# Latent attention beside a feed-forward: the values' products of the interleaved stage, four key blocks to a score step

**Profiler page.** How to read it: one execution, slowest core, us unless ns; L and a number is a source line. 1 busy time by engine, 2 the same in 40 slices (tenths; PEclk the granted TensorE clock), 3 DMA queues, 4 the chain that set the end, 5 groups by cost and what they waited for, 6 DMA issues and landing times.

```text
span 2624.9 us, 35868 instructions; the slowest of 8 cores (2576.0 to 2624.9 us)
## 1 busy us (share of the span) xinstructions
PE 2372.9 (90%) x11072; PEld 1077.2 (41%) x11072; DVE 1526.0 (58%) x2638; ACT 748.4 (29%) x1449; POOL 412.7 (16%) x635
## 2 busy tenths in 40 slices
PE   4956689798999999799998999989999999999998
PEld 1323344243444444344443444434444444444443
DVE  2466635787778884547774223348877777613344
ACT  3456611565556663003442000002212212200000
POOL 5655500000000001101111100001111111110000
PEclk9977799799999999999999999999999999999999
DMA  9778885699999999967999477668897666577667
GB/s 155 135 141 150 145 215 159 116 169 143 148 148 164 163 147 156 182 162 131 173 185 193 90 150 155 124 65 133 156 172 106 86 88 87 86 150 164 138 149 196
DMA packets 464938, 378.92 MB, mean 144 GB/s; under 512 B 334064, under 2 KB 362736, under 8 KB 462448
## 3 DMA queue, kind: packets, MB, share of 16 engines
q0 software_dynamic: 77424, 168.39, 43.7%
q1 hardware_dynamic: 387328, 208.24, 35.8%
HBM read 399.68 MB, written 65.01 MB: 177 GB/s over the span
## 4 chain that ended last, share of the span: by engine, by line
PE 68%; DMA 14%; DVE 5%; issue 5%; SPq 3%; ACT 2%; POOL 2%; DVEq 0%; ACTq 0%; POOLq 0%
PE SC L1140 8%; PE SA L1140 7%; PE SB L1140 6%; PE SD L1140 5%; PE SD L1079 5%; PE SD L1195 5%; PE SC L1195 5%; PE SA L1195 5%; PE SB L1195 5%; DMA PTo<-PGo 3%; DMA PTo<-P 3%; PE SC L1079 3%; PE SC L1005 2%; SPq L572 2%; PE SA L977 2%
## 5 line engine op out<-in xcount | busy, mean ns | idle before, releaser
L1519 DVE TENSOR_REDUCE nmx<-SA 128x1 f32<-128x1024 f32 (+7 forms) x171 | 188.6, 1103 | 58.0 <-PE SA L977 34.5
L1313 ACT ACTIVATE P<-SA,nmx 128x1024 bf16<-128x1024 f32 x128 | 142.9, 1116 | 164.3 <-DVE nmx L1519 162.0
L1519 DVE TENSOR_REDUCE nmx<-SB 128x1 f32<-128x384 f32 (+7 forms) x171 | 129.1, 755 | 63.5 <-PE SB L983 62.9
L1588 DVE TENSOR_SCALAR dw<-dw 128x2048 bf16<-128x2048 bf16 x40 | 27.3, 690 | 212.5 <-DMA dw<-wd 212.5
L1477 ACT COPY zt<-SA 128x512 f32<-128x512 f32 x8 | 4.7, 587 | 505.4 <-PE SA L1195 499.5
L1079 PE MATMUL SD<-yT,gw 128*128 128x512 f16 x512 | 130.4, 381 | 0.0
L1588 DVE TENSOR_SCALAR dwf<-dwf 128x2048 bf16<-128x2048 bf16 x43 | 29.5, 689 | 172.3 <-DMA dwf<-wd 149.9
L1140 PE MATMUL SA<-ys_m,a_0a 128*128 128x512 f16 x512 | 122.6, 383 | 7.7 <-DVE ys_m L1642 7.7
L1079 PE MATMUL SD<-yT,uw 128*128 128x512 f16 x512 | 128.6, 379 | 0.0
L884 POOL DMA_DIRECT2D a_0a<-wg x128 | 68.2, 534 | 379.1 <-PE SA L1140 168.0
L1140 PE MATMUL SA<-yT,a_0a 128*128 128x512 f16 x512 | 121.5, 380 | 0.6 <-DVE zt L1648 0.6
(11 more groups left out here) (283 smaller groups left out, 4730.4 us busy)
## 6 DMA issues: line engine op xcount, KB each, us to landing
a_0a<-wg POOLq DMA_DIRECT2D x128, 256.0 KB, 5.8
a_1a<-wu POOLq DMA_DIRECT2D x128, 256.0 KB, 5.9
dwf<-wd POOLq DMA_DIRECT2D x43, 512.0 KB, 7.2
dw<-wd POOLq DMA_DIRECT2D x40, 512.0 KB, 8.8
z_d<-zy SPq DMA_DIRECT2D x72, 256.0 KB, 4.3
rl<-z_d SPq DMA_DIRECT2D x72, 256.0 KB, 7.1
zy<-y_d SPq DMA_DIRECT2D x64, 256.0 KB, 10.9
gw<-wg POOLq DMA_DIRECT2D x24, 512.0 KB, 7.2
```

What stands on the lines that cost most here:

```text
L1313: s.activation(probs(h, i)[:, k0:k1], score_bank(st)[:, 0:k1 - k0], AF.Exp, bias=nmx[:, g % 4, c, i % 4:i % 4 + 1], accum_out=lsum[:, g % ...
L1519: v.tensor_reduce(nmx[:, g % 4, c, i % 4:i % 4 + 1], score_bank(st)[:, 0:k1 - k0], AX.X, ALU.max, negate=True).then_inc(vM, 1)
L1588: v.tensor_scalar(buf[:, :], buf[:, :], -128.0, None, ALU.add).then_inc(vWd, 1)
```

**Old kernel.**

- time before, median of three: 2650.54 us (2633.06 to 2890.52)
- profiled execution, its own time: 2626.42 us
- its span, slowest core: 2624.9 us (cores 2576.0 to 2624.9)
- TensorE busy: 2372.9 us, 90%
- VectorE busy: 1526.0 us, 58%
- ScalarE busy: 748.4 us, 29%
- chain that ended last: PE 68%, DMA 14%, DVE 5%, issue 5%
- scores, exponentials of the interleaved stage: first at 464.9 us, last at 1002.9 us

**Computes.**

```python
c_kv = x @ W_dkv;  x_dq = x @ W_dq;  k_rope = rope(x @ W_kr)
q_nope = einsum('bsk,hkc->bhsc', x_dq, W_qc)
q_rope = rope(einsum('bsk,hkr->bhsr', x_dq, W_qr))
k_nope = einsum('bsk,hkc->bhsc', c_kv, W_uk)
v      = einsum('bsk,hkd->bhsd', c_kv, W_uv)
score  = q_nope . k_nope + q_rope . k_rope          # 16 heads, causal
attn   = softmax(score / sqrt(128))
x = layernorm(x + concat_heads(attn @ v) @ W_o)
gate = silu(qlinear(x, wq_gate));  up = qlinear(x, wq_up)   # 5632 hidden
x = layernorm(x + qlinear(gate * up, wq_down))      # weights: int - 128, scaled
```

**Patch.** The value products that stand in one step cover four key blocks in place of two, in the second of the two plans alone. A group of 12 key blocks then takes three steps in place of six, one of 16 takes four in place of eight.

```diff
 AV0, OUT0 = plan_values(0, NS0, LAG0, 2, 0)
-AV1, OUT1 = plan_values(NS0, NSTEP, LAG1, 2, 1)
+AV1, OUT1 = plan_values(NS0, NSTEP, LAG1, 4, 1)
 END0 = OUT0[NG0 - 1] + 2
 END1 = OUT1[NG - 1] + 1
 HEAD1 = {OUT1[g]: g for g in OUT1}
```

**Forecast.** The prediction took TensorE to bound the changed stage, 97.01 us busy of 100. Saving 15 us at transposes and losing 19 us at exponentials gave about +4 us; it predicted 2652 us, between 2625 and 2685, chance 0.92 within 2%.

**Effect.** The edit cost 0.84% of the run time.

The kernel became slower: 2666.64 us against 2649.49 us (medians of 12 runs each), and the ratio is 1.0084, 95% interval 1.0055 to 1.0113, about 22 us. Executions that ran longer with one die at a lower clock, or over 1.5% above the fastest, are in the medians and left out of every ratio and mean here.

The account below looks back on a forecast made before the run.

Parts of the forecast that it names:

- the sum: Stage from about 465 to 1010 us: 15 us saved and 19 us lost, about 4 us slower, 0.2% of the kernel.
- the saving: Transposes in the score stage: their buffer comes free earlier, so TensorE's 20.1 us of waits shrink; 15 us saved.
- the cost: Two runs of short steps per head: TensorE's 33.0 us of waits for exponentials would grow by 19 us.
- What bounds the stage: Score stage, about 465 to 1010 us: TensorE bounds it, 97.01 us busy of 100, VectorE not far behind with 85.68.
- Its reason: Steps 2, 3, 10 and 11 of a head: divisions make 2.2 us of VectorE against 1.6 us of TensorE.
- Half of it is hidden by scores running two steps ahead: Runs of short steps: of 1.2 us that VectorE falls behind, 0.6 us counts, times 32, or 19 us.
- the wrong backlog: Each of a head's two runs of short steps: VectorE falls behind by about 1.2 us.
- The other side: Short steps: lookahead hides nothing, each head loses 4 us, time 2710 us, over 2% slower; chance of slower 0.05.
- The tail only moves unit products: Tail: unit products only move from one loop into the next; no time was counted for it.

**Why the prediction was in its range and wrong in its cause.**

The main cause of the slower kernel: the value products, four key blocks to a step, leave nine of sixteen score steps with no value work. Ahead of the steps 2, 4, 10 and 12 of a head, two steps hold 3.0 to 3.2 us of TensorE's work where they held 3.5 to 4.0 us, and a score step's PSUM tensor comes back only after scores, maximum, exponential and accumulator read, 3.6 to 4.1 us on average in both kernels. TensorE waits for the rest. Scores are late by 36.5 us in the stage where they were late by 14.5 us; with the gate and up products moved so that all steps had as many matmuls as before, and the values still four key blocks to a step, they were late by 19.2 us and the stage fell from 544.3 to 523.9 us.

- *The forecast was 2652 us, range 2625 to 2685, no change over 2%.* Measured were 2666.64 us and a ratio of 1.0084. In the range and on the side that was named, but the 22 us of this ratio are not the 4 us of the sum (and 2652 is less than the stated 2650.54 plus 4). In the stage the sum missed 8 us, 5 in the saving and 3 in the cost; about 10 us lie behind the stage, and a second comparison of the two kernels had a ratio of 1.0039 (0.9995 to 1.0082), 13 us in the mean span. A range of 60 us does not test a sum of 4.
- *What bounds the stage.* Right: TensorE. Before, it was busy for 97.01 of 100 us, and whatever delays its next matmul lengthens the stage.
- *The saving: 15 us at the transposes, because their buffer comes free earlier.* The mechanism fits: the waits fell from 15.5 to 7.3 us (mean of eight cores); they were 8.2 us with four blocks a step and the steps evened out, and 13.6 us with two blocks a step and the steps made uneven. The size was 10.2 us by the starts of the matmuls, two thirds of the estimate. The estimate came from the slowest core, whose waits of 20.1 us were above the mean.
- *The cost: 19 us more waits for exponentials in the short steps.* The size was close, 22.0 us by the starts of the matmuls, 16.5 us by the list of waits, which shows each too short.
- *Its reason: VectorE falls behind in steps with divisions, 2.2 us of its work against 1.6 us of TensorE's.* This is the step that failed. With the divisions cut to 64 columns VectorE lost 43 us of work and the scores were late by the same 36.5 us: the divisions stand behind the maxima for which the late scores wait. VectorE's other work does lengthen the trip, by 0.13 to 0.66 us at the four steps, but it did so before the change too (0.08 to 0.49 us). Counting an engine's work per step was the wrong sum; the chain of one step through three engines was the right one. Its legs stood in the profile before: 1.22 us maximum and 1.116 us exponential, which with two score matmuls, the accumulator read and the gaps make 3.5 us, against 3.2 us of matmuls in two short steps. With the first chunk's maximum over half its columns (0.69 us) the lateness fell to 16.4 us.
- *Half of it is hidden by scores running two steps ahead.* There was no such slack: two steps ahead is the trip itself, as the scores alternate between two PSUM tensors. That half and the wrong backlog happened to meet the true size, by luck.
- *The other side, 4 us lost per head and 2710 us.* It would have needed every short step to cost its trip; late were steps 2, 4, 10 and 12 of a head, by 0.40 to 0.86 us, 2.4 us a head in all and 1.5 us more than before.
- *The tail only moves unit products.* The kernel with four blocks a step and its steps evened out has the same earlier end of the value products and took 1568 us behind the stage against 1565 us before. The changed kernel took 1580 and 1574 us in its two profiles. Why is open.

The Trainium skill, in "Perfetto Trace Analysis" under "Optimization Strategy", says that the same gap repeating on the engine that should be saturated can mean too little SBUF or PSUM for the next tile. The trace agrees as far as it goes: the gaps sit at the same four steps in nearly every head (step 12 is on time in 7% of them), and the scores behind them start 0.14 us after the read that frees their PSUM tensor. The Trainium skill's remark in "Perfetto Trace Analysis" under "Optimizing Scalar/DVE Operations", that engines which aren't saturated and still cause bubbles may be helped by breaking up instructions, fits VectorE at 80.07 us of 100 here, but a maximum in two pieces was not tried. A third PSUM tensor for the scores was not tried either, so that more PSUM would end the gaps is not shown.

**What to carry to other kernels.**

When work is regrouped on the bounding engine, compare the smallest sum of its work between two uses of a buffer with the buffer's whole round trip (3.0 to 3.2 us against 3.6 to 4.1 us here), before comparing engines' busy time. When asking whether a busy engine lengthens the trip, look at what stands ahead of the trip's instruction in its program, not at its work in the step. If the round trip is longer, fill the emptied steps with other work: four key blocks a step with the gate and up products moved made the stage 9 us shorter than before the change, though the whole kernel's ratio, 0.9976 (0.9941 to 1.0011), isn't clear of 1. A buffer freed earlier does pay, but what it pays must be read over all cores, not from the slowest.

**What the runs showed of the hardware that was not expected.**

The start times repeat closely where no DMA takes part: two kernels that differ by 43 us of VectorE work in the stage, none of it close ahead of the maxima that matter, had scores late by the same 0.50, 0.64, 0.40 and 0.86 us, means over 15 heads and six cores. The waits for DMA do not: in one execution of the kernel before, the eight cores waited 11.8 to 20.1 us for the same transposes.

A division of 64 columns still took 233 ns in the trace, where one of 1024 took 475 ns, so cutting the columns by sixteen only halved it.
